# First block of z1 kept in SBUF, gate and up thresholds in the seventh output tile, a halved last step and maxima by four groups

### What is the reference?

```python
xn = layernorm(x)
s = layernorm(attention(layernorm(xn) * g_norm) @ Wout) * g_out      # 16 heads of 128
gate = bitlinear(xn, w_gate); up = bitlinear(xn, w_up)               # 2048 -> 8192
y = silu(gate) * up
z = fwht(y)                                                          # Hadamard over 8192 channels
g = silu(bitlinear(z, w_down))                                       # 8192 -> 2048
out = x + s * g

def bitlinear(x, w):        # int8 activations per token, ternary weights
    return act_quant(x) @ weight_quant(w).T
def act_quant(x):           # one maximum per token over all channels
    scale = 128 / clip(max(abs(x), axis=-1), EPS)
    return clip(round(x * scale), -128, 127) / scale
def weight_quant(w):        # one mean over the whole matrix
    scale = 1 / clip(mean(abs(w)), EPS)
    return clip(round(w * scale), -1, 1) / scale
```

### What was edited?

The first token block of z1 gets a buffer of its own, `z1r0` (32 KB of each partition). Channel blocks 0 to 59 of it are read from HBM during the last step of stage 1, blocks 60 to 62 after their stores, and block 63 is copied from `z1st` inside SBUF. The last step of stage 1 works in two halves of 512 tokens. The maxima of stage 2 are taken over four groups at a time. The gate and up thresholds, the signs and the ternary slabs of channel block 0 are made while the seventh and eighth output tiles run, and the barriers in front of stages 1 and 2 are gone for TensorE, VectorE and ScalarE. The late down loads wait for the eight Hadamard groups of the first token block, and the stored down weights are read back ahead of z1.

```diff
@@ SBUF and PSUM
-        wsg = sbt("wsg", [128, 2, D], BF16, fx)
-        wt = sbt("wt", [128, 2, 2, DC, 128], F8, fx)
+        wt0 = sbt("wt0", [128, 2, DC, 128], F8, fx)
+        wsg0 = sbt("wsg0", [128, D], BF16, fx)
+        wsg1 = sbt("wsg1", [128, D], BF16, fx)
+        wt1 = sbt("wt1", [128, 2, DC, 128], F8, fx)
...
+        z1r0 = sbt("z1r0", [128, AC, 2, 128], BF16, fx)
...
+        pq = [pst(f"pq{i}", [128, 512], F32, pp) for i in range(2)]
         pzw = [pst(f"pzw{i}", [128, 512], F32, pp) for i in range(2)]
-        pq = [pst(f"pq{i}", [128, 512], F32, pp) for i in range(2)]
@@ sync: end of stage 1
+                if oc == AC - 1:
+                    sync.wait_ge(wd_q, NTER)
+                    for b in range(2):
+                        sync.wait_ge(st_z1[b], 16 * (Z0 // 2))
+                    for g in range(0, NG, 2):
+                        sync.dma_start(out=z1r0[0:2 * Z0, g * QG:(g + 2) * QG, :, :].rearrange("p q h t -> p q (h t)"),
+                                       in_=z1_rd[0, 0:2 * Z0, g * QG:(g + 2) * QG, :]).then_inc(ld_z0, 16)
                 if oc:
                     stz1(oc - 1)
+            sync.wait_ge(st_z1[0], 16 * (AC // 2))
+            sync.wait_ge(st_z1[1], 16 * (AC // 2 - 1))
+            sync.dma_start(out=z1r0[2 * Z0:2 * AC - 2, :, :, :].rearrange("p q h t -> p q (h t)"),
+                           in_=z1_rd[0, 2 * Z0:2 * AC - 2, :, :]).then_inc(ld_z0, 16)
+            sync.wait_ge(z_lo, AC)
+            for z in range(2):
+                sync.dma_start(out=z1r0[2 * AC - 2 + z:2 * AC - 1 + z, :, :, :].rearrange("p q h t -> p q (h t)"),
+                               in_=z1st[z * 64:(z + 1) * 64, 1, 0, :, :].rearrange("q h t -> q (h t)")
+                               ).then_inc(ld_z0, 16)
             stz1(AC - 1)
...
+            for g in range(GRES, GLATE):
+                ldwd8(g)
+            for n in range((NW - 1) * NG):
+                ldz1(n)
@@ gpsimd: late down loads
-            gpsimd.wait_ge(ld_z1[2], 16)
+            gpsimd.wait_ge(z2_mm, 2 * NG)
@@ tensor: output tiles and stage 1
             for t8 in range(TT):
+                if t8 == TT - 1:
+                    tensor.wait_ge(m_sum, 1)
+                    tensor.wait_ge(w_ev, 4 * (TT - 2))
+                    mm(pwo[1][:, 0:2], ones32[:], wsum[:, 0:2], True, True).then_inc(m_bc, 1)
...
+            tensor.wait_ge(w_ev, 4 * (TT - 1))
-            begin_stage(tensor, 1)
...
+                if (oc, mi) == (AC - 1, 1):
+                    order = [(c, ns) for ns in range(2) for c in range(DC)]
...
+                    if (oc, ns) == (AC - 1, 1):
+                        t.then_inc(h_mm, 1)
+                        tensor.wait_ge(y_lo, oc + 2)
...
-            begin_stage(tensor, 2)
@@ vector: tile 6 of stage 0
             for t in range(TT):
                 p = t % 2
+                if t == 6:
+                    gate_up_scales()
...
+                if t == 6:
+                    tern_half(0, 0)
                 vector.wait_ge(w_ev, 4 * (t + 1))
                 vector.tensor_mul(sT[:, p, :], sT[:, p, :], goB[:]).then_inc(n_rdy, 1)
                 if t == 6:
+                    tern_half(0, 1)
+                if t == 5:
                     vector.wait_ge(m_act, act_count[N1 - 1])
...
@@ vector: last step, by token halves
+            vector.tensor_mul(yv[:, 0:512], pu[:, 0:512], sg[:, 1, 0:512]).then_inc(y_rdy, 1)
+            y_low(AC - 1, 0, slice(0, 512))
+            vector.wait_ge(u_mm, AC + 1)
+            vector.tensor_mul(yv[:, 512:S], pu[:, 512:S], sg[:, 1, 512:S]).then_inc(y_rdy, 1)
+            y_low(AC - 1, 1, slice(512, S))
+            z_low(AC - 1, 0, slice(0, 4))
+            z_low(AC - 1, 1, slice(4, NW))
@@ vector: maxima
-            def zmax(w, g):
-                vector.wait_ge(z2_ev, 2 * (w * NG + g) + 2)
-                rows = z2[:, g, :].rearrange("p (q t) -> p t q", q=QG)
+            def zmax(w, half):
+                vector.wait_ge(z2_ev, 2 * (w * NG + 4 * half + 3) + 2)
+                rows = z2[:, 4 * half:4 * half + 4, :].rearrange("p g f -> p (g f)").rearrange("p (q t) -> p t q", t=128)
...
             zmax(0, 0)
             zmax(0, 1)
...
-            zmax(0, 7)
-            ternary_late(0)
             scales(0)
             quant(0, 0)
...
+            for g in range(1, NG):
+                quant(0, g)
+                ternary_late(g - 1)
+            ternary_late(NLATE - 1)
@@ scalar: tile 6 of stage 0, and first block of stage 2
+                if t == 6:
+                    scalar.wait_ge(m_thr, 1)
+                    sign_half(0, 0)
...
+                if t == 6:
+                    sign_half(0, 1)
...
+            for g in range(NG):
+                z_evict(0, g)
...
             t_evict(0, 0)
...
+            for g in range(1, NG):
+                t_evict(0, g)
+                sign_late(g - 1)
+            sign_late(NLATE - 1)
```

More of the change, by code:

```diff
@@ L36 @@
 GRES = NRES // 8
+Z0 = 60
 MAGIC = 12582912.0
@@ L101, in build_program @@
         sh64 = sbt("sh64", [128, 128], BF16)
-        gT = sbt("gT", [128, DC], F32)
         epsB = sbt("epsB", [128, 4], F32)
@@ L111, in build_program @@
         wsum = sbt("wsum", [128, 3], F32)
-        wdabs = sbt("wdabs", [128, AC], F32)
         amaxv = sbt("amaxv", [128, 1], F32)
@@ L126, in build_program @@
         fx = ExitStack()
+        gT = sbt("gT", [128, DC], F32, fx)
+        wdabs = sbt("wdabs", [128, AC], F32, fx)
         sh128 = sbt("sh128", [128, 128], BF16, fx)
@@ L209, in build_program @@
         z1st = sbt("z1st", [128, 2, NW, 2, 128], BF16, fx)
-        wdraw = sbt("wdraw", [128, 3, D], F32, fx)
-        wdsg = sbt("wdsg", [128, 2, D], BF16, fx)
         wd8s = sbt("wd8s", [128, 2, D], F8, fx)
+        pw = ExitStack()
+        wdraw = sbt("wdraw", [128, 3, D], F32, pw)
+        wdsg = sbt("wdsg", [128, 2, D], BF16, pw)
+        pw.close()
+        z1r0 = sbt("z1r0", [128, AC, 2, 128], BF16, fx)
         fx.close()
@@ L233, in build_program @@
         z1r = sbt("z1r", [128, 3, QG, 2, 128], BF16, ph)
-        z2 = sbt("z2", [128, NG, 1024], F32, ph)
         y2T = sbt("y2T", [128, NY, QG, 128], BF16, ph)
         zmx = sbt("zmx", [128, 128], F32, ph)
+        gap = sbt("gap", [128, 16], F32, ph)
+        z2 = sbt("z2", [128, NG, 1024], F32, ph)
         zmg = sbt("zmg", [128, 128], F32, ph)
@@ L271, in build_program @@
         wd_sgn, wd_q, st_wd = sem("wd_sgn"), sem("wd_q"), sems("st_wd", 2)
-        ld_wd8, ld_z1 = sems("ld_wd8", NG), sems("ld_z1", 3)
+        ld_wd8, ld_z1, ld_z0 = sems("ld_wd8", NG), sems("ld_z1", 3), sem("ld_z0")
         z2_mm, z2_ev, z_q, z_s2 = sem("z2_mm"), sem("z2_ev"), sem("z_q"), sem("z_s2")
@@ L466, in stz1 @@
             def stz1(oc):
-                sync.wait_ge(z_lo, oc + 1)
+                sync.wait_ge(z_lo, oc + 2 if oc == AC - 1 else oc + 1)
                 sync.dma_start(out=z1_scr[oc], in_=z1st[:, oc % 2, :, :, :].rearrange("p w h t -> p (w h t)")
@@ L495, in sync_prog, with ldwd8, ldz1 @@
             begin_stage(sync, 2)
-            def ldz1(m):
-                if m >= 3:
-                    sync.wait_ge(z2_mm, 2 * (m - 3) + 2)
[L500 to L508, removed]
+            def ldwd8(g):
+                sync.dma_start(out=wd8[:, (g - GRES) * QG:(g - GRES + 1) * QG, :],
+                               in_=wd_scr[:, g * QG:(g + 1) * QG, :]).then_inc(ld_wd8[g], 16)
+            def ldz1(n):
+                m = n + NG
+                if n >= 3:
+                    sync.wait_ge(z2_mm, 2 * (m - 3) + 2)
+                sync.dma_start(out=z1r[:, n % 3, :, :, :].rearrange("p q h t -> p q (h t)"),
+                               in_=z1_rd[m // NG, :, (m % NG) * QG:(m % NG + 1) * QG, :]).then_inc(ld_z1[n % 3], 16)
+            for g in range(GRES, GLATE):
+                ldwd8(g)
+            for n in range((NW - 1) * NG):
+                ldz1(n)
         def gpsimd_prog(gpsimd):
@@ L710, in tensor_prog @@
             for t8 in range(TT):
+                if t8 == TT - 1:
+                    tensor.wait_ge(m_sum, 1)
+                    tensor.wait_ge(w_ev, 4 * (TT - 2))
+                    mm(pwo[1][:, 0:2], ones32[:], wsum[:, 0:2], True, True).then_inc(m_bc, 1)
                 for c in range(DC):
-                    for n in range(4):
+                    for n in (1, 2, 3, 0) if t8 == TT - 1 and c == 0 else range(4):
                         if c == 0 and t8 >= 2:
                             tensor.wait_ge(w_ev, 4 * (t8 - 2) + n + 1)
+                        if t8 == TT - 1 and c == 0 and n == 0:
+                            tensor.wait_ge(m_thr, 1)
                         t = mm(pwo[t8 % 2][:, n * 512:(n + 1) * 512], qhT[:, c, t8 * 128:(t8 + 1) * 128],
@@ L717, in tensor_prog @@
                 t.then_inc(w_mm, 1)
-            tensor.wait_ge(m_sum, 1)
+            end_stage(tensor)
             tensor.wait_ge(w_ev, 4 * (TT - 1))
-            mm(pwo[0][:, 0:2], ones32[:], wsum[:, 0:2], True, True).then_inc(m_bc, 1)
```

(178 more changed lines are left out.)

### Where does the old version spend its time?

The page is one execution under the profiler, slowest core; times in us unless marked ns, Lnnn a source line. Parts: engine busy times, 40 slices in busy tenths (PEclk is TensorE's granted clock), DMA queues, the critical chain, the costliest instruction groups (busy, mean ns, idle before and its releaser), DMA issues.

```text
span 2264.2 us, 32465 instructions; the slowest of 8 cores (2243.6 to 2264.2 us)
## 1 busy us (share of the span) xinstructions
PE 2040.7 (90%) x11204; PEld 1004.1 (44%) x11204; DVE 1482.3 (65%) x1442; ACT 1365.7 (60%) x1349; POOL 62.3 (3%) x119
## 2 busy tenths in 40 slices
PE   3578989999997999999999999999956798999997
PEld 2444446666443444444444444444422344444443
DVE  6885657667335666666669988888847566665651
ACT  5775589999664777677766666666634323333320
POOL 0000000000000000000000000000000011100111
PEclk8689999999998999999999999999987999999998
DMA  8997879998785999899977889998949444434322
GB/s 250 296 275 228 237 245 274 279 283 286 257 294 195 308 320 323 306 323 319 322 250 251 279 265 307 310 309 297 310 130 310 131 131 131 125 112 108 112 59 72
DMA packets 147839, 544.39 MB, mean 240 GB/s; under 512 B 11232, under 2 KB 76896, under 8 KB 95328
## 3 DMA queue, kind: packets, MB, share of 16 engines
q1 hardware_dynamic: 137264, 487.80, 65.8%
q0 software_dynamic: 10416, 54.53, 10.2%
HBM read 501.39 MB, written 58.72 MB: 247 GB/s over the span
## 4 chain that ended last, share of the span: by engine, by line
PE 66%; DMA 11%; DVE 8%; ACT 7%; issue 6%; SPq 0%; DVEq 0%; ACTq 0%; POOL 0%; POOLq 0%
PE pd L562 18%; PE pu L562 14%; PE pg L562 13%; PE pwo L562 5%; PE psS L562 4%; DMA wdraw<-WdT 4%; PE pav L562 4%; ACT attnU L1323 4%; PE qp L562 3%; DMA wraw<-WuT 3%; PE pzw L562 2%; PE pz L562 2%; DMA z1r<-z_scr 2%; DVE wd8s L1067 1%; DMA xt<-x_own 1%
## 5 line engine op out<-in xcount | busy, mean ns | idle before, releaser
L562 PE MATMUL pg<-iaT,wt 128*128 128x512 bf16 x2048 | 455.0, 380 | 15.7 <-DVE wt L1041 15.7
L562 PE MATMUL pu<-iaT,wt 128*128 128x512 bf16 x2048 | 454.6, 380 | 0.0
L1041 DVE SCALAR_TENSOR_TENSOR wt<-wraw,thrB,wsg 128x2048 fp8e4<-128x2048 f32 x128 | 295.6, 2347 | 38.2 <-ACT wsg L1354 37.9
L562 PEld LDWEIGHTS pg<-iaT,wt 128*128 128x128 fp8e4 x2048 | 200.8, 98 | 259.1 <-issue 19.1
L562 PEld LDWEIGHTS pu<-iaT,wt 128*128 128x128 fp8e4 x2048 | 200.9, 98 | 243.7 <-issue 3.9
L1323 ACT ACTIVATE attnU<-psS,ksc 128x1024 bf16<-128x1024 f32 x256 | 263.1, 1111 | 9.1 <-PE psS L562 7.1
L1354 ACT ACTIVATE wsg<-wraw,thrB 128x2048 bf16<-128x2048 f32 x128 | 249.8, 1993 | 16.9 <-DMA wraw<-WuT 8.8
L562 PE MATMUL pd<-wd,y2T 128*128 128x512 fp8e4 x1024 | 227.9, 380 | 0.0
L1361 ACT CAST yhi<-yv 128x1024 bf16<-128x1024 f32 x64 | 66.9, 1045 | 221.0 <-DVE yv L1097 221.0
L562 PE MATMUL pd<-wd8k,y2T 128*128 128x512 fp8e4 x768 | 178.0, 388 | 14.5 <-ACT sil L1408 11.0
L1429 ACT COPY z<-pzw 128x512 f32<-128x512 f32 x128 | 69.3, 588 | 186.2 <-PE pzw L562 186.0
(11 more groups left out here) (155 smaller groups left out, 2288.9 us busy)
## 6 DMA issues: line engine op xcount, KB each, us to landing
wraw<-WgT SPq DMA_DIRECT2D x126, 1024.0 KB, 10.4
wraw<-WuT SPq DMA_DIRECT2D x126, 1024.0 KB, 11.3
wdraw<-WdT SPq DMA_DIRECT2D x101, 1024.0 KB, 9.9
z_scr<-z1st SPq DMA_DIRECT2D x64, 512.0 KB, 5.5
z1r<-z_scr SPq DMA_DIRECT2D x64, 512.0 KB, 5.5
xt<-x_own SPq DMA_DIRECT2D x8, 1024.0 KB, 10.7
wq<-WqG POOLq DMA_DIRECT2D x4, 2048.0 KB, 20.1
wout<-WoutG POOLq DMA_DIRECT2D x4, 2048.0 KB, 19.9
```

The costliest lines, as they stand in the source:

```text
L562: return tensor.matmul(out, w, x, start=start, stop=stop, skip_group_check=skip)
L1041: vector.scalar_tensor_tensor(wt[:, oc % 2, mi, :, :], wraw[:, sl, :], thrB[:, mi:mi + 1], wsg[:, mi, :], ALU.is_gt, ALU.min, saturate=Fal ...
```

### How long did it take before?

| | us |
|---|---|
| median of 3 runs | 2282.22 (2261.89 to 2544.25) |
| profiled execution: time, span of its slowest core | 2265.77, 2264.2 |
| spans of the eight cores | 2243.6 to 2264.2 |
| TensorE matmul busy | 2040.7 (90%) |
| VectorE busy | 1482.3 (65%) |
| ScalarE busy | 1365.7 (60%) |
| HBM traffic over the span | 247 GB/s |

### What was predicted before the run?

TensorE was taken to set the pace inside the stages, with the change acting where it stands still. Gains of 12 + 20 = 32 us, 1.4%, gave a predicted 2240 us, range 2217 to 2261.

### Faster or slower?

New time over old: 1.0111, so slower.

The changed kernel is slower: median 2287.24 us over 18 runs against 2264.98 us over 18 runs of the kernel before, ratio 1.0111 with a 95% interval of 1.0093 to 1.0129. The forecast was 2240 us. Each ratio is to the kernel before as it ran in the same set; there its median was 2263.21 us for the first four experiments and 2263.33 us for the last.

The account below looks back on a forecast made before the run.

Parts of the forecast that it names:

- the first boundary: Last output tile to first gate chain: 18.7 us, less about 2 for VectorE and 4 for loading, leaves about 12 gained.
- the second boundary: Last up chain to down matmuls: first down matmul 24 us sooner, end of the late-slab wait 20 us sooner.
- a slab would pass every 4.3 us: Block 0 of stage 2: a late down slab every 4.3 us passes VectorE behind a quantisation.
- The loads, which the prediction thought would set this end: Block 0: late slabs (8 MB) and stored ones (6 MB) still have to arrive, about 55 us at 280 GB/s.
- a reduction over four groups at 5 us: Stage 2 maxima: eight of 1.9 us each become two, perhaps 5 us each.
- the wait at 3 us in block 1: Block 1 of stage 2: a 3 us wait for larger maxima about cancels a transfer wait that goes.
- The prediction's own sentence on how it might end slower: Saturated DMA stalls slabs, the 4 MB load delays the end, maxima cost 6 us in seven blocks: 2290 us; slower 0.04.
- The start of the loading queue behind its barrier: First boundary: the queue starts only some 2 us earlier, with DMA engines 95% busy, so 4 us are taken off.

Follow-up runs that it names:

- the first four experiments: Changed kernel with late signs ahead of evictions, 2266.67 us; with maxima group by group, 2268.41; with both, 2246.12; kernel before with only the late-slab order, 2282.41.
- the last: Changed kernel with late signs ahead of evictions, maxima group by group, and the first block's four large reads issued by GpSimd instead of SyncE: 2244.90 us, 0.9909.

### Why was the prediction wrong?

The prediction took off 12 us at the first boundary (stage 0 to 1) and 20 at the second (stage 1 to 2), gave 2240 us and a range up to 2261 us. Measured were 2287.24 us against 2264.98, 1.1% slower. The gain of the first boundary was there, that of the second hardly; two costs, one not seen and one taken too small, outweighed them. (Two of its numbers do not come out: 32 us off the 2265.77 us of the profiled execution are 2234 us, not 2240, and 14 MB at 280 GB/s are 50 to 52 us, not 55. Neither bears on the miss.)

**The main cause** is in the first token block (block 0) of the last stage, where eight down slabs are made ternary "late", between the quantisations. The prediction said a slab would pass every 4.3 us and TensorE go on some 70 us after the last up chain (the 32 matmuls of the last channel block of stage 1), 20 sooner. The 4.3 us are VectorE's own work, 2.35 for the compare and 1.90 for the quantisation, without what it waits for: this is the step that failed. In the new order ScalarE takes a slab's sign only after it has evicted the group that VectorE quantises just ahead, and VectorE quantises the next group only after comparing with that sign. Each engine's queue is in order, so these steps form a ring of 7.52 us for a slab against 4.55 before. TensorE waited 26.1 us for it instead of 5.4, and went on 107.8 us after the last up chain instead of 88.7 (medians). With the sign put ahead of the eviction, two lines swapped, the changed kernel took 2266.67 us, 20.6 less. The same order put alone into the kernel before took it to 2282.41 us, 1.0075 of its time, and its wait from 5.4 to 26.5 us. The loads, which the prediction thought would set this end, did not: they were issued by the same rule in the swapped kernel, and in the wait the DMA engines were busy for a third of the time.

**The second cause** is the maxima: every token block of stage 2 needs the maximum of each token before it is quantised, and the change takes them in two reductions over four groups where there were eight over one. The prediction saw that they could make TensorE wait, but sized a reduction over four groups at 5 us, and so put the wait at 3 us in block 1 and none behind it. It takes 7.1 us: four times the elements of the old one, 3.75 times its 1.90 us. It starts only when the last Hadamard group is evicted, and the down matmuls between that and the need for the result take 3.6 us in block 0 and 7.1 us in the later blocks. The row of each later block reads

```profile
2191.98 0.46 PE L588 MATMUL pq<-sid,zmx 128*128 128x128 f32 x2 [1.66 <-DVE zmx L1178]
```

that is 5.07 us once and 1.67 us six times, 15 us in waits alone. With the maxima by single groups the changed kernel took 2268.41 us, 18.8 less. Of the 4 us that the waits leave, 1.7 are the slower clock behind the first of them: the sixteen down matmuls after it took 5.30 us (granted clock 0.67) where the others take 3.62. The rest was not isolated. The prediction's own sentence on how it might end slower named this wait, at 6 us in each of seven blocks and together with stalls of the DMA engines, and priced 2290 us, outside its own range. That this is near the measured time is luck: the waits were 15 us and not 42, and the ring is not in that sum.

**The two together** account for the outcome: with both repaired the kernel took 2246.12 us, 0.9929 of the kernel before (0.9906 to 0.9952), 41.1 us less than as changed. Each against the kernel before of its own set, that is -17 us, where the change as made has +22. By the medians over the cores, the last up chain then ends 16.2 us sooner than in the kernel before, TensorE goes on in block 0 18.3 us sooner, and the end comes 18.9 us sooner: nearly all that is left of the gain is made ahead of the second boundary.

**First boundary: right.** The prediction took 12 us off. The first gate matmul came 14.9 us sooner (medians), and its chain ran at full clock, on the slowest core 7.07 us where it was 9.55. The start of the loading queue behind its barrier did cost something, as foreseen: on the slowest core ScalarE waited 7.28 us for the first down slab of stage 1, TensorE then 4.19 us in the second step. At the matmul that adds up the down weights' sums, half way through the stage, that core stood at 1164.8 us and the same core before at 1175.9, 11.1 ahead (10.5 by the medians of the eight).

**Second boundary: far too large.** The second Hadamard (the 64-point one that opens stage 2) was to come 9 us after the last up chain and the first down matmul 33 us after it. They came 24.6 and 53.9 us after it, against 16.8 and 57.0 before (medians). The step that failed here is the time for the first block's data to be in SBUF: the large reads stand in SyncE's queue ahead of the store of channel block 62, which takes 10.3 us to land, and the last read and the copy of 5.4 us wait for it. With these reads issued by GpSimd, and both causes above repaired, the wait before the second Hadamard fell from about 20 to about 16 us; the rest is not settled. All eight groups then ran without the wait of 9.6 us in their middle that the kernel before has, so the first down matmul came 3 us sooner after the up chain all the same, and not 24. Even with both causes repaired TensorE went on 86.5 us after the last up chain, 2 us sooner than the 88.7 before, where the prediction had 20.

On the size of a reduction: the Trainium skill, "VectorE: DVE Perf Modes", section "Rules for kernel authors", says to expect the slowest of the rates, 1x, from `tensor_reduce`. With one element a cycle and the 0.96 GHz of that page's section "Specifications" this gives an estimate of 4.3 us for 4096 elements, and the prediction's 5 us lay near it. The trace has 7.1 us, against 2.28 us for a maximum over 2048 elements that lie side by side: 1.74 ns an element against 1.11. The Trainium skill, "SBUF — State Buffer", section "Door 1: The DMA port swizzle (why `[64,N]` ≈ `[32,N]`)", states that SBUF is read in lines of 16 bytes and that an access which crosses to a new line pays; these reductions step 512 bytes from element to element. The rows agree with it, but no run here changed the step alone, so that the order of the reading is what costs is not shown.

### What carries over to other kernels?

When two in-order queues pass work back and forth, write down the ring: the period is the sum of the steps between two passes of the same point, unless each queue has its next independent step ahead of the one that waits. A busy time per item on one engine is only the lower bound. Before merging small operations into a large one on the way to a result, take the time from the last input to the result, not the total; and take the new size from a row with the same access pattern, which here would have given 4 x 1.90 = 7.6 us.

### What did the runs show of the hardware?

Issuing large reads of 512-byte pieces held the issuing engine: the second to fourth of the four reads of 960 KB took SyncE 3.0, 4.6 and 5.5 us each in the run with both repairs, and the store behind them could not be issued meanwhile.

```profile
1648.48 13.68 SPq L499 DMA_DIRECT2D z1r<-z_scr  x4
1662.26 4.11 SPq L475 DMA_DIRECT2D z_scr<-z1st  x1
```

From GpSimd the same four took 4.76 us to issue. That the size of the pieces is what makes the issue long was not tested.

And a wait of TensorE cost more than its length: behind the wait of 26.06 us the first four matmuls ran at a granted clock of 0.50 (1.2 of 2.4 GHz) and took 1.87 us, where the same four take 1.03 at full clock, and the sixteen behind them took 4.16 instead of 3.62. The kernel before has the same 1.87 and 4.16 us behind its wait of 5.35 us: between these two the extra of 1.4 us did not grow with the wait.
